# Router logits of the last chunk from gated and xn with combined weights, and the last attention step's orders on VectorE and ScalarE

## The chip, the cores and the metric

One core of one Trainium2 chip runs the whole layer. The metric is the device time of one execution in microseconds (us), the median of several. Engine names in the rows: PE is TensorE, PEld its weight loads, DVE is VectorE, ACT is ScalarE, POOL is GpSimd, SP is SyncE, which here only issues transfers. A trailing q (SPq, POOLq) is the engine's sequencer.

## The reference

Two sequences of 1024 tokens, width D = 256 (2048 tokens in all). First a gated linear attention with 8 heads, in chunks of 128 tokens, then a mixture of 8 experts of width 512 with top-p routing:

```
x  = x + attn(layernorm(x))                     # o = normalised heads; y = (silu(g) * o) @ Wo
xn2 = layernorm(x)                              # over D, eps 1e-5
probs = softmax(xn2 @ router_w.T)               # 8 experts
w = probs, kept from the largest down while the sum ahead is <= 0.9, else 0
out = x + sum over e of w[:, e] * ((silu(xn2 @ gate_w[e].T) * (xn2 @ up_w[e].T)) @ down_w[e].T)
```

With mu the mean over D, layernorm is (x - mu) / sqrt(var + eps). So the router's logits can be written as rstd2 * (x @ rw_mid), where rw_mid is the router's weight with its mean over D taken off, and x of the second norm is the sum of the layer's input and y, so x @ rw_mid = input @ rw_mid + (silu(g) * o) @ (Wo @ rw_mid).

## The kernel before

**Attention.** The sequences are cut into 8 chunks; one step handles chunk n of both sequences (2 x 128 tokens, NB = 2). Steps are a software pipeline: step n attends chunk n, projects chunk n+1 (`project`), and finishes chunk n-1 (`finish`): output projection, residual, second norm, its transpose and its router logits. Step -1 only projects. Steps 2 to 5 of VectorE and ScalarE (2 to 6 of TensorE) are a hardware loop, the others are written out. Each engine has its own program with its order written by hand (`pe_step`, `vec_step`, `act_step`); they meet in semaphores alone.

The finishing of chunk i: `gated` = normed * gate_silu (VectorE), `project_out(i)` (TensorE, 8 matmul records), `residual(i)` (VectorE: x2 and its sum), `squares2` and `row_scale` (ScalarE: rstd2), `normalise2(i)` (VectorE: x2n, which SyncE also stores as `token_rows`), `turn_x2(i)` (TensorE: transpose into pX), `take_x2T(i)` (ScalarE: copy to x2nT), `route(i)` (TensorE: logits, 4 matmuls with 8 columns, 8 records), `take_logits(i)` (VectorE).

**The last step (n = 7).** It projects nothing and finishes chunks 6 and 7 one after the other. The router's first part (`route_parts[0]`, chunks 0 to 4) is ranked meanwhile: comparisons on VectorE (L629), three products on GpSimd (L288 to L292), then `route_keep(0)`, `count_kept(0)`, `route_slots(0)`, `route_places(0)` and `mark_columns`. `split_lo(0, 0, m)` makes the low half of a third m of expert 0's weights (wlo, L580) from `split_hi` (whi, L347) and the loaded weights.

**Between attention and experts.** The router's second part (chunks 5 to 7) runs as one chain from the last logits: `route_shift(1)` (L608), exponentials, ranks, `route_keep(1)` (keep, then wts), `count_kept(1)` on TensorE, `route_slots(1)` (L656), tile and place marks, `build_list(0)` on TensorE, `write_list`, `next_gather` (idx_g, L899). Then GpSimd gathers the first block's rows by two indirect transfers (L304), VectorE takes them and the experts begin. Before the first gather GpSimd waits for SyncE's stores: all x2, all rows, and the four stores of wts (L230). SyncE issues in program order: x2 and rows of chunks 6 and 7, wts of part 0, wts of part 1, and then, after a wait for three `wlo_d`, the loads of expert 1 (`load_expert(1)`, L205, three of 512 KB).

`keep_clock(m)` issues m matmuls of 128x128 (two records each) whose result nobody reads. It stands in TensorE's program wherever it would else be idle.

**Experts.** Blocks of 256 tokens, 25 of them here; TensorE does three products for each high and low half (L1262 to L1264, L1297 to L1299).

## Time and profile before

| | us |
|---|---|
| median of 3 runs | 426.47 (426.42 to 428.88) |
| the profiled execution | 424.82 |
| its span, first to last instruction | 423.1 |
| mean granted TensorE clock | 0.979 |
| PE busy in the span | 393.5 (93%) |
| DVE / ACT / POOL busy | 270.5 / 205.0 / 151.2 |
| store of a chunk's x2n, issue to landing, median | 2.2 |
| twelve keep_clocks from 154.44, nearly all at granted clock 0.50 | 5.20 |
| ten keep_clocks from 160.19, at granted clock 1.00 | 2.48 |

All rows below come from the profiled execution and have its times, in us from the start of the span. The median of the runs is 1.65 us above that execution.

### The profile page before, as it was taken

What the parts mean: (1) busy time and instruction counts of PE and PEld (TensorE: products, weight loads), DVE (VectorE), ACT (ScalarE), POOL (GpSimd) and SP (SyncE); (2) the same over time, 40 slices, a digit from 0 to 9 for tenths busy, and PEclk for the clock granted to TensorE, in tenths of its full rate; (3) what the DMA queues carried; (4) which work ended last, traced back from release to release, by engine and by line L of the source; (5) the groups of instructions that cost most, each with busy time, mean ns of one, the idle gap of its engine ahead of it and who ended that gap; (6) DMA issues with size and microseconds to landing.
All of it is one profiled execution on the core that took longest, in us unless ns stands there. A gap on an engine that the chain in (4) does not pass through costs nothing.

```text
span 423.1 us, 9161 instructions
## 1 busy us (share of the span) xinstructions
PE 393.5 (93%) x3209; PEld 352.6 (83%) x3210; DVE 270.5 (64%) x602; ACT 205.0 (48%) x431; POOL 151.2 (36%) x137
## 2 busy tenths in 40 slices
PE   7989999999998787699999999999999999999970
PEld 6866777777776587699999999999999999999970
DVE  3697786686778766476675684775575684574330
ACT  1558657656665340254544554643543654543430
POOL 4000000000002102326555564566466554665553
PEclk9999999999999979899999999999999999999996
DMA  6700010110100025116428237265227346243331
GB/s 185 279 1 27 25 51 8 42 50 0 50 29 21 26 81 165 51 41 162 101 45 214 43 76 203 45 162 101 39 43 212 55 82 182 48 61 56 57 63 29
DMA packets 29196, 33.92 MB, mean 80 GB/s; under 512 B 5926, under 2 KB 23280, under 8 KB 29168
## 3 DMA queue, kind: packets, MB, share of 16 engines
q0 software_dynamic: 9888, 13.39, 18.3%
q1 hardware_dynamic: 17296, 19.08, 13.4%
q10 hardware_dynamic: 1984, 1.08, 0.9%
q8 instruction: 17, 0.28, 0.3%
q14 instruction: 11, 0.09, 0.1%
HBM read 23.33 MB, written 10.95 MB: 81 GB/s over the span
## 4 chain that ended last, share of the span: by engine, by line
PE 82%; DVE 7%; ACT 3%; issue 3%; DMA 2%; POOL 1%; POOLq 1%; DVEq 0%; ACTq 0%
PE pS L1262 7%; PE pQG L1014 7%; PE pS L1263 6%; PE pS L1264 6%; PE pVY L1014 6%; PE pVY L1297 5%; PE pQG L1262 5%; PE pQG L1263 5%; PE pQG L1264 5%; PE pVY L1299 5%; PE pVY L1298 5%; PE pS L1053 4%; PE pZ L1014 3%; PE pX L1284 3%; PE pO L1116 2%
## 5 line engine op out<-in xcount | busy, mean ns | idle before, releaser
L316 POOL DMA_INDIRECT out_dram<-ybuf,idx_s x50 | 84.2, 1684 | 63.3 <-ACT ybuf L536 51.3
L304 POOL DMA_INDIRECT xg<-token_rows,idx_g x56 | 57.9, 1035 | 72.0 <-issue 36.2
L1262 PE MATMUL pS<-xhi,whi 128*128 128x256 f32 x200 | 59.5, 298 | 2.3 <-DVE xlo L931 1.7
L1297 PE MATMUL pVY<-whi,hhi 128*128 128x256 f32 x200 | 59.1, 296 | 0.6 <-DVE hlo L956 0.6
L1263 PE MATMUL pS<-xlo,whi 128*128 128x256 f32 x200 | 57.0, 285 | 0.0
L1264 PE MATMUL pS<-xhi,wlo 128*128 128x256 f32 x200 | 56.7, 284 | 0.0
L1262 PE MATMUL pQG<-xhi,whi 128*128 128x256 f32 x200 | 56.4, 282 | 0.0
L1263 PE MATMUL pQG<-xlo,whi 128*128 128x256 f32 x200 | 56.3, 282 | 0.0
L1299 PE MATMUL pVY<-whi,hlo 128*128 128x256 f32 x200 | 56.3, 282 | 0.0
L1298 PE MATMUL pVY<-wlo,hhi 128*128 128x256 f32 x200 | 56.3, 281 | 0.0
L1264 PE MATMUL pQG<-xhi,wlo 128*128 128x256 f32 x200 | 56.1, 280 | 0.0
L526 ACT ACTIVATE hhi<-hid 128x512 fp32r<-128x512 f32 x50 | 31.4, 628 | 43.2 <-DVE hid L951 43.0
L288 POOL TENSOR_TENSOR ties<-ties,earlier 128x640 f32<-128x640 f32 x1 | 1.5, 1543 | 127.5 <-DVE ties L629 127.5
L956 DVE TENSOR_TENSOR hlo<-hid,hhi 128x512 fp32r<-128x512 f32 x50 | 34.4, 688 | 19.0 <-ACT hhi L526 18.9
L1262 PEld LDWEIGHTS pS<-xhi,whi 128*128 128x128 f32 x200 | 38.3, 192 | 7.1 <-DVE xlo L931 5.4
L1297 PEld LDWEIGHTS pVY<-whi,hhi 128*128 128x128 f32 x200 | 37.7, 189 | 0.8 <-DVE hlo L956 0.8
L1263 PEld LDWEIGHTS pS<-xlo,whi 128*128 128x128 f32 x200 | 38.4, 192 | 0.0
L1264 PEld LDWEIGHTS pS<-xhi,wlo 128*128 128x128 f32 x200 | 38.3, 192 | 0.0
L1298 PEld LDWEIGHTS pVY<-wlo,hhi 128*128 128x128 f32 x200 | 37.7, 189 | 0.0
L1299 PEld LDWEIGHTS pVY<-whi,hlo 128*128 128x128 f32 x200 | 37.7, 188 | 0.0
L1262 PEld LDWEIGHTS pQG<-xhi,whi 128*128 128x128 f32 x200 | 37.6, 188 | 0.0
L1263 PEld LDWEIGHTS pQG<-xlo,whi 128*128 128x128 f32 x200 | 37.6, 188 | 0.0
(186 smaller groups left out, 826.0 us busy)
## 6 DMA issues: line engine op xcount, KB each, us to landing
raw<-in_L_ffn_gate_w_dram SPq DMA_DIRECT2D x8, 512.0 KB, 3.9
raw<-in_L_ffn_up_w_dram SPq DMA_DIRECT2D x8, 512.0 KB, 5.1
raw<-in_L_ffn_down_w_dram SPq DMA_DIRECT2D x8, 512.0 KB, 6.1
out_dram<-x SPq DMA_DIRECT2D x7, 256.0 KB, 2.1
token_rows<-x2n SPq DMA_DIRECT2D x7, 256.0 KB, 2.2
xs<-in_L_attn_x_dram SPq DMA_DIRECT2D x2, 768.0 KB, 7.6
xg<-token_rows,idx_g POOLq DMA_INDIRECT x56, 2.9
out_dram<-ybuf,idx_s POOLq DMA_INDIRECT x50, 3.8
```

The lines of the kernel that those rows point to most:

```text
L304: e.indirect_dma_start(out=xg[:, u, :], out_offset=None, in_=rows[:, :], in_offset=bass.IndirectOffsetOnAxis(ap=idx_g[:, u:u + 1], axis=0) ...
L316: e.indirect_dma_start(out=sums[:, :], out_offset=bass.IndirectOffsetOnAxis(ap=idx_s[:, u:u + 1], axis=0), in_=ybuf[:, u * D:(u + 1) * D], ...
L526: e.activation(hhi[h][:], hid[h][:], ACT.Copy).then_inc(S[f"hhi_d{h}"], 1)
L956: e.tensor_tensor(hlo[h][:], hid[h][:], hhi[h][:].bitcast(F32), ALU.subtract).then_inc(S[f"hlo_d{h}"], 1)
L1014: last = e.matmul(dst, lhs(k), rhs(k), start=(k == 0), stop=(k == KD - 1))
L1053: last = e.matmul(to[:, u, r], k_inv[rows_of, b, :], q_pair[rows_of, :, b, :], start=True, stop=True, skip_group_check=True)
L1262: e.matmul(out_c, whi[q][:, w], xhi[:, x], start=(k == 0), stop=False)
L1263: e.matmul(out_c, whi[q][:, w], xlo[:, x], start=False, stop=False)
L1264: last = e.matmul(out_c, wlo[q][:, w], xhi[:, x], start=False, stop=(k == KD - 1))
L1297: e.matmul(y, hhi[h][:, x], whi[q][:, w], start=opens, stop=False, skip_group_check=True)
L1298: e.matmul(y, hhi[h][:, x], wlo[q][:, w], start=False, stop=False, skip_group_check=True)
L1299: last = e.matmul(y, hlo[h][:, x], whi[q][:, w], start=False, stop=ends, skip_group_check=True)
```

## The change

1. TensorE, between step -1 and step 0: three fewer `keep_clock`, then `wo` is transposed (4 transposes) and the router weight's mean is taken with a matrix of 1/D; ScalarE copies the transposed wo (`woT`), VectorE subtracts the mean (`rw_mid`). After step 0 TensorE multiplies the two into `wo_rw` (4 matmuls of 8 columns), which VectorE copies in step 0. The first third of expert 0's weights is split after step 0 instead of before it (both engines). After step 1 VectorE makes `std_last`. GpSimd has one more memset at its start.
2. Step 6 on VectorE: the second comparison comes ahead of `take_logits(5)`; the product `gated` of chunk 6 moves into step 7, behind the two masks.
3. Step 7: `out_squares` ahead of `gate_sigmoid` on ScalarE; on VectorE the reduction of `route_keep(0)` becomes `route_before(0)` between `gate_argument` and `silu`; `split_lo(0, 0, 2)` leaves the step and stands behind `starts`, ahead of `mark_tiles(1)`; `mark_columns` is done in two halves; x2nT of chunk 6 is copied by VectorE.
4. The logits of chunk 7: instead of transpose, copy and `route(7)`, TensorE does `lg_y` = gated @ wo_rw right behind `project_out(7)` and `lg_x` = xn @ rw_mid behind it; VectorE scales lg_x by std_last, adds lg_y and multiplies by rstd2. `normalise2(7)` (only for the stored rows) moves behind `route_keep(1)`. `keep_clock` is 0, 3, then 10 and 8 where it was 4, 3, then 12 and 10.

```diff
@@ -68,7 +68,8 @@
         head_means = sb("head_means", [P, KD, H])
-        rw_sb = sb("rw_sb", [P, KD, E])
+        rw_sb = sb("rw_sb", [P, KD, E]); rw_mid = sb("rw_mid", [P, KD, E]); wo_rw = sb("wo_rw", [P, KD, E]); woT = sb("woT", [P, KD, D]); mean_mat = sb("mean_mat", [P, P])
+        std_last = sb("std_last", [P, NB]); lg_x = sb("lg_x", [P, NB, E]); lg_sum = sb("lg_sum", [P, NB, E])
         ident = sb("ident", [P, P]); upto = sb("upto", [P, P])
@@ -131,7 +132,7 @@
-            "wkg_ps wkg_d head_means_d wv_d "
+            "wkg_ps wkg_d head_means_d wv_d mean_mat_d woT_ps woT_d rw_mean_ps rw_mid_d wo_rw_ps wo_rw_d std_last_d lg_y_ps lg_x_ps lg_x_d lg_sum_d "
@@ -164,6 +165,8 @@
         scores_last = pQG[:].rearrange("p (u r l i) -> p u r l i", u=2, r=2, l=2)
+        pWoT = pO[:].rearrange("p (k n) -> p k n", k=KD); pMean = pVY[:, 0:E]; pWoRw = pZ[:, 400:400 + KD * E].rearrange("p (k c) -> p k c", k=KD)
+        pLgY = pGate[:, 0:NB * E].rearrange("p (b c) -> p b c", b=NB); pLgX = pGate[:, NB * E:2 * NB * E].rearrange("p (b c) -> p b c", b=NB)
         pOut = pO[:].rearrange("p (l b i) -> p l b i", l=2, b=NB)
@@ -247,6 +250,7 @@
             e.memset(state[:], 0.0).then_inc(S["const"], 1)
+            e.memset(mean_mat[:], 1.0 / D).then_inc(S["mean_mat_d"], 1)
             e.wait_ge(S["filled"], 4)
@@ -460,15 +464,13 @@
                     split_hi(0, 0, 2)
+                    out_squares()
                     gate_sigmoid()
-                    out_squares()
                     out_scale()
...
                         row_scale(i)
-                    take_x2T(prv)
-                    take_x2T(n)
                     return
@@ -498,8 +500,10 @@
             input_scale(2, stat_parts[2])
+            e.wait_ge(S["woT_ps"], 1)
+            e.activation(woT[:], pWoT, ACT.Copy).then_inc(S["woT_d"], 1)
+            act_step(0, True, True, False, scale=(3, stat_parts[3]))
             split_hi(0, 0, 0)
-            act_step(0, True, True, False, scale=(3, stat_parts[3]))
             split_hi(0, 0, 1)
@@ -641,10 +645,14 @@
-            def route_keep(part):
+            def route_before(part):
                 c = route_parts[part]
...
                 e.tensor_reduce(before[:, c], ranks_before[:, c], AX.X, ALU.add).then_inc(S["before_d"], 1)
+
+
+            def route_keep(part):
+                c = route_parts[part]
                 e.wait_ge(S["before_d"], part + 1)
@@ -765,33 +773,49 @@
-                def gate_out():
+                def normalise_out():
                     e.wait_ge(S["out_rstd_d"], n + 1)
                     e.tensor_tensor(normed[:].rearrange("p l n -> p (l n)"), pO[:], out_rstd[:].rearrange("p l n -> p (l n)"), ALU.mult).then_inc(S["normed_d"], 1)
-                    e.wait_ge(S["normed_d"], n + 1)
-                    e.wait_ge(S["gate_silu_d"], n + 1)
-                    if finish:
-                        e.wait_ge(S["y_ps"], prv + 1)
+
+                def gate_product(i):
+                    e.wait_ge(S["normed_d"], i + 1)
+                    e.wait_ge(S["gate_silu_d"], i + 1)
+                    if not count(i):
+                        e.wait_ge(S["y_ps"], i)
                     e.tensor_tensor(gated[:], normed[:], gate_silu[:], ALU.mult).then_inc(S["gated_d"], 1)
...
                     mask(1)
+                    gate_product(prv)
                     gate_argument()
+                    route_before(0)
                     silu()
-                    split_lo(0, 0, 2)
                     route_keep(0)
-                    gate_out()
+                    normalise_out()
+                    gate_product(n)
                     residual(prv, pVY)
+                    route_slots(0)
+                    route_places(0)
                     residual(n, pQK)
                     normalise2(prv)
-                    route_slots(0)
-                    route_places(0)
-                    normalise2(n)
+                    e.wait_ge(S["lg_x_ps"], 1)
+                    e.wait_ge(S["std_last_d"], 1)
+                    e.tensor_tensor(lg_x[:], pLgX, std_last[:].unsqueeze(2).broadcast_to([P, NB, E]), ALU.mult).then_inc(S["lg_x_d"], 1)
                     e.wait_ge(S["slot_parts_d"], 2)
+                    half = route_parts[0].stop // 2
+                    mark_columns(0, 0, half)
+                    e.wait_ge(S["x2nT_ps"], prv + 1)
+                    e.wait_ge(S["lg_ps"], prv)
+                    e.tensor_copy(x2nT[:].rearrange("p k n -> p (k n)"), pX[:]).then_inc(S["x2nT_d"], 1)
+                    e.wait_ge(S["lg_x_d"], 1)
+                    e.wait_ge(S["lg_y_ps"], 1)
+                    e.tensor_tensor(lg_sum[:], pLgY, lg_x[:], ALU.add).then_inc(S["lg_sum_d"], 1)
+                    mark_columns(0, half, half)
                     take_logits(prv)
-                    mark_columns(0, route_parts[0].start, route_parts[0].stop)
-                    take_logits(n)
+                    e.wait_ge(S["lg_sum_d"], 1)
+                    e.wait_ge(S["rstd2_d"], n + 1)
+                    e.tensor_tensor(logits[:, NB * n:NB * n + NB, :], lg_sum[:], own(rstd2, n)[:].unsqueeze(2).broadcast_to([P, NB, E]), ALU.mult).then_inc(S["lg_d"], 1)
                     return
@@ -817,15 +841,19 @@
                 gate_lower()
+                if attend and count(n):
+                    e.wait_ge(S["wo_rw_ps"], 1)
+                    e.tensor_copy(wo_rw[:], pWoRw).then_inc(S["wo_rw_d"], 1)
                 if route:
...
                     route_compare(0, ALU.is_equal)
+                    route_compare(0, ALU.is_gt)
                 if finish:
...
                 if attend:
-                    gate_out()
-                if route:
-                    route_compare(0, ALU.is_gt)
+                    normalise_out()
+                    if not route:
+                        gate_product(n)
             normalise_chunk(0, 0)
@@ -845,12 +873,15 @@
             input_stats(stat_parts[2])
-            split_lo(0, 0, 0)
+            e.wait_ge(S["rw_mean_ps"], 1)
+            e.tensor_tensor(rw_mid[:], rw_sb[:], pMean.unsqueeze(1).broadcast_to([P, KD, E]), ALU.subtract).then_inc(S["rw_mid_d"], 1)
             e.wait_ge(S["rstd_d"], 3)
             vec_step(0, True, True, False, ahead=True, look=stat_parts[3])
+            split_lo(0, 0, 0)
             split_lo(0, 0, 1)
...
             e.wait_ge(S["rstd_d"], 5)
+            e.scalar_tensor_tensor(std_last[:], mean_var[:, :, NCH - 1, 1], EPS, rstd[:, :, NCH - 1], ALU.add, ALU.mult).then_inc(S["std_last_d"], 1)
             with e.Fori(2, NCH - 2) as n:
@@ -861,7 +892,9 @@
             route_rank(1)
+            route_before(1)
             route_keep(1)
+            normalise2(NCH - 1)
             route_slots(1)
@@ -913,6 +946,7 @@
             e.tensor_copy(starts[:, 1:E + 1], src[:]).then_inc(S["starts_d"], 1)
+            split_lo(0, 0, 2)
             e.wait_ge(S["starts_d"], 2)
@@ -1078,6 +1112,8 @@
                         e.wait_ge(S["lg_d"], n - 1)
+                    elif not count(n):
+                        e.wait_ge(S["wo_rw_d"], 1)
                     for b in range(NB):
@@ -1175,16 +1211,21 @@
                     project_out(prv, pVY)
+                    count_kept(0)
                     e.wait_ge(S["masked_d"], NB * n + NB)
                     project_out(n, pQK)
-                    count_kept(0)
-                    keep_clock(4)
+                    e.wait_ge(S["wo_rw_d"], 1)
+                    for b in range(NB):
+                        last = proj(pLgY[:, b, :], lambda k: gated[:, k, b * P:(b + 1) * P], lambda k: wo_rw[:, k, :])
+                    last.then_inc(S["lg_y_ps"], 1)
+                    e.wait_ge(S["rw_mid_d"], 1)
+                    for b in range(NB):
+                        last = proj(pLgX[:, b, :], lambda k: xnT[:, k, b * P:(b + 1) * P], lambda k: rw_mid[:, k, :])
+                    last.then_inc(S["lg_x_ps"], 1)
                     e.wait_ge(S["out_log_d"], n + 1)
                     turn_x2(prv)
+                    keep_clock(3)
                     route(prv)
-                    turn_x2(n)
-                    keep_clock(3)
-                    route(n)
                     return
@@ -1229,23 +1270,36 @@
             pe_step(-1, False, True, False)
-            keep_clock(8)
+            keep_clock(5)
             e.wait_ge(S["w_o"], 16)
             e.wait_ge(S["w_r"], 16)
+            for kd in range(KD):
+                for ki in range(KD):
+                    last = e.transpose(pWoT[:, kd, ki * P:(ki + 1) * P], wo[:, ki, kd * P:(kd + 1) * P], ident[:])
+            last.then_inc(S["woT_ps"], 1)
+            e.wait_ge(S["mean_mat_d"], 1)
+            e.wait_ge(S["v_d"], 1)
+            proj(pMean, lambda k: mean_mat[:], lambda k: rw_sb[:, k, :]).then_inc(S["rw_mean_ps"], 1)
             pe_step(0, True, True, False)
+            e.wait_ge(S["woT_d"], 1)
+            e.wait_ge(S["rw_mid_d"], 1)
+            e.wait_ge(S["z_low_d"], 2)
+            for ki in range(KD):
+                last = proj(pWoRw[:, ki, :], lambda k: woT[:, k, ki * P:(ki + 1) * P], lambda k: rw_mid[:, k, :])
+            last.then_inc(S["wo_rw_ps"], 1)
             pe_step(1, True, True, True)
...
             pe_step(NCH - 1, True, False, True)
-            keep_clock(12)
+            keep_clock(10)
             count_kept(1)
-            keep_clock(10)
+            keep_clock(8)
...
                 e.wait_ge(S["tile_ids_d"], ei + 1)
-                e.wait_ge(S["place_hot_d"], 2 * ei + 2)
+                e.wait_ge(S["place_hot_d"], 2 * ei + 3)
                 for t in range(NT):
...
                 last.then_inc(S["list_ps"], 1)
```

## Rows read from the trace of the kernel before

**Rows 1.** Busy time by stretch: stretch, length, PE, PEld, DVE, ACT, POOL, clock, DMA

```profile
37.00:50.00 13.00, 13.00 (x93) 9.82 (x93) 12.03 (x34) 8.31 (x23) 0.00 (x0) 1.00 0.12 42
180.00:423.00 243.00, 229.15 (x1956) 223.86 (x1955) 145.37 (x280) 111.85 (x219) 135.50 (x100) 0.98 0.42 92
```

**Rows 2.** Chain that ended last, step 7: start, length, engine, what, line, count

```profile
135.90 2.26 DVE masked L703 x2
138.17 1.54 DVE sigm L728
...
140.27 0.59 ACT out_sq L430
...
140.90 1.14 PE pX L1147 x2
...
143.44 0.70 DVE normed L770
...
145.01 1.98 PE pQG L1014 x8
...
147.01 0.79 DVE xn L676 x4
...
148.02 1.10 ACT sq L364 x4
...
149.83 0.61 ACT x2nT L378
...
150.48 1.06 PE pZ L1014 x8
...
152.87 1.74 PE pZ L1014 x8
...
154.83 0.21 DVE logit_max L608
```

**Rows 3.** Timeline of TensorE and GpSimd, start of step 7

```profile
134.36 0.60 PE L1053 MATMUL pQG<-q_pair,k_inv 32*128 32x256 f32 x4
...
137.60 1.54 POOL L292 TENSOR_TENSOR ranks_before<-ranks_before,probs 128x640 f32<-128x640 f32 x1
```

**Rows 4.** Line 667 alone: mark_columns, ns min/median/max

```profile
L667 DVE TENSOR_TENSOR place_hot<-place_i,iota_b x16: 950/1225/1481, 151.7 to 339.7; 128x1024 f16<-128x1024 f16 x8, 128x1024 f16<-128x1024 int32 x6, 128x1280 f16<-128x1280 int32 x1, 128x768 f16<-128x768 int32 x1
```

**Rows 5.** Chain that ended last, from the second part's slots to the first rows

```profile
160.38 0.20 DVE slot_i L656
...
164.13 0.18 DVE idx_g L899
...
166.88 3.45 DMA xg<-token_rows,idx_g
```

**Rows 6.** Timeline of SyncE: last store of wts, first load of expert 1

```profile
160.34 0.49 SPq L230 DMA_DIRECT2D token_rows<-wts  x1
...
161.16 0.40 SPq L205 DMA_DIRECT2D raw<-in_L_ffn_gate_w_dram  x1
```

**Rows 7.** Timeline of TensorE and ScalarE, steps 0 and 1; brackets: idle before, releaser

```profile
23.59 1.10 PE L1014 MATMUL pZ<-xnT,wkg 128*128 128x256 f32 x4 [1.03 <-DVE state L715]
...
36.39 0.43 PE L1083 MATMUL pZ<-v,k_end 128*32 128x64 f32 x16 [0.44 <-ACT k_end L392]
...
35.03 1.04 ACT L347 ACTIVATE whi<-raw 128x1024 fp32r<-128x1024 f32 x1
```

**Rows 8.** Line 304 at 195.7 us alone: one gather, its issue and its landing

```profile
L304 POOL DMA_INDIRECT xg<-token_rows,idx_g x1: 986/986/986, 195.7 to 195.7; - x1
...
DMA to landing us min/median/max: 4.7/4.7/4.7
```

**Rows 9.** Timeline of SyncE at that time

```profile
195.76 0.37 SPq L205 DMA_DIRECT2D raw<-in_L_ffn_gate_w_dram  x1
```

**Rows 10.** Busy time by stretch, as rows 1: the list stage

```profile
153.00:155.00 2.00, 2.00 (x10) 2.00 (x11) 0.56 (x3) 0.00 (x0) 0.00 (x0) 0.50 0.04 8
167.00:171.00 4.00, 0.57 (x6) 0.41 (x5) 1.19 (x3) 0.00 (x0) 1.51 (x1) 1.00 0.26 70
```

## The prediction

> **What bounds the kernel now.** I read the busy time by stretch first. In an attention step TensorE is busy the whole 13.00 us of 13.00, in the experts 229.15 of 243.00 [rows 1]. So in both what counts is when TensorE gets in, and every shift ahead of a stretch passes through it. Between them lies a stretch of some 35 us, from step 7 to the first expert block, that no engine fills; there I read the chain of waits. Its path in step 7 goes masks, gate argument, squares, variance, normed, project_out(7), residual(7), squares of x2, then transpose, copy, logits of 6, transpose, logits of 7, and the second routing part starts at 154.83 [rows 2]. From there a single chain on VectorE leads to the first gather. Below, times are on the clock of the kernel before, so that a difference is the gain or loss.
>
> **Step 7 up to the residual.** The masks stand behind a comparison and a product that now go elsewhere (into idle time in step 6, and behind the masks), so they start when the scores are there. The last scores end at 134.36 + 0.60 = 134.96 [rows 3], the first mask's about 0.4 earlier: masks from 134.6, and with 2.26 for both [rows 2] done at 136.85 instead of 138.16, a gain of 1.3. Next comes a hold. GpSimd's third rank product ran 137.60 to 139.14 [rows 3], and the gate argument beside it took 1.54, ending at 139.71 = 139.14 + 0.57 [rows 2], which is about what it needs by itself: it waited for GpSimd. With the comparison given earlier, GpSimd is done near 138.0; but now gated(6), also a product of two SBUF tiles, waits there first, then the argument: done at 139.2, only 0.5 earlier. That would cost the gain, if the squares still stood behind the sigmoid. They no longer do: they start when the second mask's product is done, 137.7 instead of 140.27, the variance (1.14) ends at 139.5 instead of 142.04. The sigmoid (0.6) runs until 139.9, and the two ScalarE steps for out_rstd, 142.04 to 143.44 = 1.4 [rows 2], follow it: normed starts at 141.2 instead of 143.44. Gain 2.25 up to here, bounds 1.6 (GpSimd gets the port before the comparison) and 2.4. project_out(7) goes from 145.01 to 142.75, residual(7) from 147.01 to 144.75 [rows 2].
>
> The hold agrees with the Trainium skill, "SBUF — State Buffer", section "Who interferes with whom": a VectorE instruction with two SBUF inputs contends with a GpSimd instruction that reads SBUF, and the later one waits in full. By that rule the masks (one input in PSUM) pass freely, as they did.
>
> **The logits.** Removed from the path: transpose and copy of chunk 7, a keep_clock, and route(7), which at half clock took 1.74 [rows 2]. Added on TensorE behind project_out(7): two products like route, each between 0.8 and 1.06 (the second is the product at 150.48) [rows 2], done at 146.4 to 146.8. rstd2 of chunk 7 is ready at 144.75 + 1.0 (residual and mean) + 1.65 (1.10 of squares [rows 2] and two small steps) = 147.4. Neither is what ends last now: chunk 6 still takes the old way, and its copy now stands in VectorE's program. VectorE: residual(7) and mean until 145.75; normalise2(6), about 0.7, until 146.4; lg_x scaling 0.2; half of the marks, 640 columns: between 768 columns in 0.95 and 1280 in 1.48 [rows 4] the slope is 1.04 ns, so 0.82, until 147.3; the copy, taken like ScalarE's 0.61 [rows 2], up to 0.7, until 148.0. route(6) 1.06 until 149.15, behind it two small VectorE steps, and the maximum starts at 149.5 instead of 154.83: gain 5.3 (bounds: 4.0 with the port lost and route(6) at half clock; 5.6).
>
> **From there to the first gather.** The chain to keep is the same. Then normalise2(7) stands in front of route_slots(1). I price it like the residual's two passes, 0.79 [rows 2]; it lies beside a TensorE step of 0.5, and wts hides some: loss 0.1, at most 0.3. route_slots(1) goes from 160.38 to 155.2, idx_g from 164.13 to 159.0 [rows 5].
> SyncE: the store of rows 7 was issued long before; now it waits for that normalise2, at 155.2, and all four wts stores stand behind it. In the old run the last of them was issued at 160.34 [rows 6], right behind wts; now five are in a row at 0.4 to 0.5 each, the last at about 157.1, and a store lands some 2 us later (2.2 for a chunk's rows in the table): 159.1. GpSimd waits for it before its first gather, and idx_g is ready at 159.2. A tie: 0.1, at most 0.5.
>
> **Early part.** Before step 0: three keep_clocks less, four transposes and a narrow product more; TensorE starts step 0 0.2 later, but it has to wait there for state anyway (idle 1.03 [rows 7]). A split on ScalarE (1.04 [rows 7]) is replaced by a 0.6 copy, a VectorE split is gone: project_z about 0.5 earlier. After step 0: wo_rw 0.8 to 1.06 on TensorE, and two splits in a row on ScalarE ahead of k_end, where TensorE already stood idle 0.44 [rows 7]: k_end is 1.04 later less the 0.5 gained, the update 0.4 to 0.5 later. VectorE is 0.7 later into step 1, and 12.03 of 13.00 busy [rows 1], so it gives no more back: 0.5, and 0.1 for the memset in front of everything. Loss 0.6, bounds 0 and 1.2. The wait for wo_rw on VectorE stands in front of normed, which waits 1.4 for ScalarE there: hidden, and if not, up to 0.5 (in the bound).
>
> **The load behind the gather.** split_lo(0, 0, 2), some 1.2 us, leaves step 7 (already counted) and stands behind starts. It fills time in which VectorE waits for the gather, so it costs nothing there. But it is the third wlo_d, for which SyncE holds the loads of expert 1. They were issued from 161.16 [rows 6], 5.7 before the second gather (166.88), whose landing took 3.45 [rows 5]. Now starts is ready at about 160.4, the split ends at 161.6, the loads go out at 161.65, and the second gather at 161.6. That meeting is in the trace: a gather at 195.7 [rows 8] and a load at 195.76 [rows 9], with 4.7 to landing. TensorE waits for just this gather. 4.3 to 4.7 in place of 3.45: loss 1.1, bounds 0 (the 3.45 itself had a slow issue in it) and 1.3.
>
> **TensorE's clock.** Granted 0.50 in 153 to 155, after a stretch of short products with gaps, and back to full after some us of keep_clock; full through 167 to 171 with 0.57 busy of 4.00 [rows 10], down right behind it. So it went down from 2.4 to 1.2 GHz after both kinds of stretch. In the new kernel TensorE ends its ten keep_clocks at 151.5 and has nothing until keep at 154.6. If it falls there, eight keep_clocks take 3.4 instead of 1.9 (twelve took 5.20 at half, ten 2.48 at full clock, in the table) and stand in front of build_list until 158.4, where 157.5 was wanted, and the list is slower too: 1.4. If not, 0. Neither row decides; I take 0.6.
>
> **Sum.** -5.3 + 0.1 + 0.1 + 0.6 + 1.1 + 0.6 = -2.8. Against the profiled execution 424.82 - 2.8 = 422.0; the median of the runs lies 1.65 higher: 423.7.
>
> **Rivals.** (a) No meeting of gather and load, and the clock stays up: -5.3 + 0.8 = -4.5, 422.0. For it: the clock survived 3.4 us of idling. Against: the split's end and the second gather fall within 0.1 us of each other. (b) The clock falls already at the 8-column products, and TensorE runs from 146 through the list and longer into the first block at 1.2 GHz: route(6) +0.7, list 1.4 instead of 0.6, and up to 1.7 in the first block (3.4 us more at half rate): -2.8 + 3.2 = +0.4, 426.9. It ends slower than before only if the half-rate work on the path grows by more than 5.6 us (each costs half of itself, against 2.8). For it: row 153 to 155 followed just such products. Against: TensorE has smaller gaps in 137 to 147 than before. Slower by over 1% would need 14 us of it. (c) The change doesn't do what it says: the last logits still wait for something of x2, here rstd2(7) or a late lg_x. By the times above they have 1.5 to 2 us of room; if lost, the gain shrinks by 1: 424.7. (d) The moved split starves the first gathers: a product of two SBUF inputs beside gathers being issued on GpSimd. As a mechanism of this kernel: the second gather's issue waits for the rest of the split or the marks, as the argument waited 0.9 for GpSimd: -2.8 + 0.9 = -1.9, 424.6. The Trainium skill, "SBUF — State Buffer", section "Who interferes with whom", infers that such a product does not hold up descriptor writing, since it takes only the read side; by that rule (d) has no cost.
>
> **How the numbers follow.** Forecast 0.52, (a) 0.18, (b) 0.12, (c) 0.06, (d) 0.08, something else 0.04, mostly slower. A measurement of this kernel tells about 1%, 4.3 us, from no change. Faster by over 1% means below 422.2: all but a bit of (a), and the low edge of the forecast: 0.22. Slower by over 1%: 0.04. The forecast's own bounds, with the port, the tie and the clock, are 421.9 to 425.5; with half of (a) below, 421.3 to 425.8.
>
> **What the profile after would show.** The maximum (`logit_max`) 5.3 earlier against the start of step 7's scores; out_sq before the sigmoid; gated(6) lengthened beside GpSimd; the last logits' releaser being route(6) and not rstd2; step 1's update 0.5 later; the last wts store landing within 0.5 us of idx_g; the second gather 4.3 or more; the granted clock in 152 to 158. The prediction is wrong if the step's path hangs elsewhere than on VectorE's order, if the gather lands in 3.0, or if the clock's stretch is longer than assumed.

## The result and the profile after

The changed kernel runs in 424.27 us (median of 13 executions, 423.48 to 426.22), the kernel before in 426.42 (13, 424.67 to 429.11): ratio 0.9939, 95% interval 0.9914 to 0.9963. That is 2.2 us or 0.6% faster; the interval leaves out 1, so the gain is real but small. The profiled execution took 424.73 (span 423.0) where that of before took 424.82 (span 423.1): profile against profile, almost nothing was gained. Both facts have to be explained. Neither profiled execution is typical of its kernel: counting all executions timed in this document, only 4 of 93 of the kernel before were faster than its own, and 15 of 22 of the changed kernel.

The busy time by stretch (stretch, length, PE, PEld, DVE, ACT, POOL, clock, DMA) answers to [rows 1]: TensorE is still what the attention steps and the experts are bound by.

```profile
37.00:50.00 13.00, 12.95 (x105) 9.89 (x106) 12.80 (x35) 8.45 (x23) 0.00 (x0) 1.00 0.12 40
180.00:423.00 243.00, 229.00 (x1953) 223.79 (x1952) 145.14 (x278) 111.59 (x218) 137.17 (x100) 0.98 0.42 92
```

The chain of waits in step 7 answers to [rows 2]:

```profile
136.48 1.22 DVE masked L711
137.69 1.50 DVE gated L785
139.20 0.61 DVE sigm L736
...
140.37 0.68 ACT out_rstd L460
...
141.73 0.70 DVE normed L778
...
143.29 3.66 PE pQG L1048 x24
147.07 0.73 DVE place_hot L675
147.80 0.69 DVE x2nT L810
148.54 1.47 PE pZ L1048 x8
...
150.32 0.21 DVE logit_max L612
```

The timelines of TensorE, GpSimd, ScalarE and VectorE in that step, for [rows 3, 4]:

```profile
133.76 0.70 PE L1087 MATMUL pS<-q_pair,k_inv 32*128 32x256 f32 x4
...
137.10 1.54 POOL L296 TENSOR_TENSOR ranks_before<-ranks_before,probs 128x640 f32<-128x640 f32 x1
...
138.46 0.60 ACT L434 ACTIVATE out_sq<-pO 128x512 f32<-128x512 f32 x1 [1.90 <-PE pO L1152]
...
147.07 0.82 DVE L675 TENSOR_TENSOR place_hot<-place_i,iota_b 128x640 f16<-128x640 int32 x1
...
150.03 0.17 DVE L701 COPY logits<-pZ 128x16 f32<-128x16 f32 x1 [0.73 <-PE pZ L1048]
```

Step 7's scores start at 133.76 where they started at 133.05. Counted from them, `normed` starts after 7.97 us (before 10.39) and `logit_max` after 16.56 (before 21.78): 5.22 earlier. The last logits were released by route(6), the old way of chunk 6 (last row), and by nothing of chunk 7.

From there to the first expert product, the chain of waits ([rows 5]), SyncE and VectorE ([rows 6]):

```profile
155.89 3.57 PE pS L1053 x16
159.46 0.40 PE pZ L1304 x16
...
160.59 0.18 DVE idx_g L932
...
163.33 5.83 DMA xg<-token_rows,idx_g
...
169.19 0.45 DVE xcur L960
...
169.77 1.10 PE pX L1338 x4
...
172.36 0.55 PE pS L1316
```

```profile
156.47 2.21 SPq L233 DMA_DIRECT2D token_rows<-wts  x4
163.37 0.40 SPq L208 DMA_DIRECT2D raw<-in_L_ffn_gate_w_dram  x1
...
161.89 0.19 DVE L948 CAST starts<-tiles_f 128x8 int32<-128x8 f32 x1
...
161.99 1.21 DVE L584 TENSOR_TENSOR wlo<-raw,whi 128x1024 fp32r<-128x1024 f32 x1
```

The split ends at 163.20, the loads of expert 1 go out at 163.37, 0.04 behind the second gather, and that gather needs 5.83 to landing instead of 3.45. The early part, for [rows 7], and the clock by stretch, for [rows 10] (eighth figure of a row):

```profile
23.23 1.10 PE L1048 MATMUL pZ<-xnT,wkg 128*128 128x256 f32 x4 [0.77 <-DVE state L723]
...
34.66 1.99 ACT L351 ACTIVATE whi<-raw 128x1024 fp32r<-128x1024 f32 x2
...
36.98 0.43 PE L1119 MATMUL pZ<-v,k_end 128*32 128x64 f32 x16 [0.59 <-ACT k_end L396]
```

```profile
153.00:155.00 2.00, 1.46 (x7) 1.16 (x6) 1.90 (x4) 0.00 (x0) 0.00 (x0) 0.50 0.00 0
155.00:160.00 5.00, 4.50 (x41) 4.47 (x42) 3.26 (x13) 0.00 (x0) 0.00 (x0) 0.57 0.37 66
167.00:171.00 4.00, 1.09 (x4) 0.71 (x4) 0.51 (x2) 0.11 (x1) 0.49 (x1) 0.50 0.66 234
```

The gain, followed through the two profiled executions (start times in us):

| mark | before | after | difference |
|---|---|---|---|
| step 7's first scores | 133.05 | 133.76 | +0.71 |
| `logit_max` | 154.83 | 150.32 | -4.51 |
| second gather | 166.88 | 163.33 | -3.55 |
| its rows used (`xcur`) | 170.35 | 169.19 | -1.16 |
| first expert product | 173.07 | 172.36 | -0.71 |
| block 1's first product | 183.02 | 182.67 | -0.35 |
| end | 423.1 | 423.0 | -0.1 |

So 4.5 us were there when the second routing part began. The gather took back 2.4. Nearly all the rest went to TensorE at half clock: at the list, at the transposes (1.09 instead of 0.63), and in the first block, where it stayed down from 166 to 176 (before from 173).

### The profile page after: what moved, and what is told of

Same layout as the page of the kernel before. It is cut to its first block, busy times and chain, and to the rows that moved or that the text cites. A ratio compares the mean times of both kernels' runs of the same rounds, so it can differ in the third digit from the quotient of the medians.

```text
span 423.0 us, 9166 instructions
## 1 busy us (share of the span) xinstructions
PE 394.7 (93%) x3207; PEld 354.5 (84%) x3208; DVE 271.2 (64%) x609; ACT 204.5 (48%) x430; POOL 152.8 (36%) x138
## 4 chain that ended last, share of the span: by engine, by line
PE 84%; DVE 5%; issue 3%; DMA 2%; ACT 2%; POOL 1%; POOLq 1%; DVEq 0%; ACTq 0%
PE pS L1316 7%; PE pQG L1048 7%; PE pVY L1048 6%; PE pS L1318 6%; PE pS L1317 6%; PE pVY L1351 5%; PE pQG L1316 5%; PE pQG L1317 5%; PE pQG L1318 5%; PE pVY L1353 5%; PE pVY L1352 5%; PE pS L1087 4%; PE pZ L1048 3%; PE pS L1053 3%; PE pX L1338 3%
## 5 line engine op out<-in xcount | busy, mean ns | idle before, releaser
L320 POOL DMA_INDIRECT out_dram<-ybuf,idx_s x50 | 85.3, 1706 | 57.9 <-ACT ybuf L540 45.9
L1318 PEld LDWEIGHTS pQG<-xhi,wlo 128*128 128x128 f32 x200 | 37.6, 188 | 0.0
```

Source lines behind the costliest of these rows:

```text
L320: e.indirect_dma_start(out=sums[:, :], out_offset=bass.IndirectOffsetOnAxis(ap=idx_s[:, u:u + 1], axis=0), in_=ybuf[:, u * D:(u + 1) * D], ...
L1318: last = e.matmul(out_c, wlo[q][:, w], xhi[:, x], start=False, stop=(k == KD - 1))
```

## The experiments

Twelve runs, four in each of three groups, each group on its own chip. The kernel before had medians of 427.73, 427.01 and 428.64 beside them, each time from a lowest value near 424.7 to one near 429.1: it is the mix that differs, and the ratios (to the kernel before, with a 95% interval) carry that. I therefore read each profile for its mechanism and compare medians mainly within a group. The changed kernel itself was timed beside the third group only; where a run of the other two is compared with it, the comparison is across chips.

**Loads of expert 1 behind the first gather.**

```
+            e.wait_ge(S["gathered"], 32)      # SyncE, ahead of the loop of loads
```

> The changed kernel with one wait more: SyncE starts the loads of expert 1 only when the first block's two gathers have landed; the split stays where the change put it. If the loads lengthened the second gather (5.83 us to landing in the changed kernel), it lands in 2.6 to 2.9 here, the first expert product starts some 3 us earlier, and the time falls by 2 to 3 us against the changed kernel's 424.3 (ratio to the kernel before near 0.988), unless the later loads make expert 1 wait. If the split and the marks on VectorE beside GpSimd's issuing lengthened it, it stays at 5 to 6 and the time at 424.3.

Measured: 422.89 (7 executions), ratio 0.9906 (0.9871 to 0.9941). The chain of waits of this kernel:

```profile
163.19 2.95 DMA xg<-token_rows,idx_g
...
168.74 5.54 DMA xg<-token_rows,idx_g
```

The second gather lands in 2.95; the first expert product starts at 169.33, 3.0 earlier than in the changed kernel. Then the second block's gather (168.74) meets the loads (issued from 166.45) and takes 5.54, and block 1 starts at 181.16, only 1.5 earlier. The meeting is shown, and that it moved. The split of expert 0 still ran beside the gathers (161.85 to 163.06): it is not what slowed them.

**Two of the three loads earlier.**

```
+            e.wait_ge(S["wlo_d"], 2); load_expert(1, (0, 1))
+            e.wait_ge(S["wlo_d"], 3); load_expert(1, (2,))
```

> The changed kernel, but two of the three loads of expert 1 (gate and up weights) go out as soon as two splits are done, that is right behind the stores of wts; only the third waits for the moved split. If it is the meeting of the loads' beginning with the second gather that counts, whatever their size, it lands in 4.3 to 5; if it is the amount in flight behind it, in 3 to 3.5, since only 512 KB start beside it. The rival (VectorE's split beside GpSimd) says 5 to 6, as in the changed kernel. Time 422.5 to 424.

Measured: 423.96 (8), ratio 0.9909 (0.9875 to 0.9943). Loads out at 160.54, 161.08 and 164.89, the second gather (164.99) 4.02 to landing: less data issued beside it, less delay. That lies between the two forecasts, 3 to 3.5 for the amount in flight and 4.3 to 5 for the meeting of the starts, so this run does not decide between them; VectorE's split, with 5 to 6, is ruled out.

**Two filler pairs instead of eight ahead of the list.**

```
-            keep_clock(8)
+            keep_clock(2)                      # between count_kept(1) and build_list
```

> The changed kernel with 2 in place of 8 clock-keeping products between the second count and the list. In the changed kernel's profile they ran at half clock until 159.46, 1.05 us after VectorE's marks were ready. If they stand on the path, the list starts with the marks here, and a run whose clock is down gains 0.9 to 1.1 us, one whose clock is up nothing: median 0.4 to 0.6 lower. Rival: the longer idle lets the clock fall more often or for longer, the first block then starts colder and gives it all back: 424.3 or up to 1 us more.

Measured: 424.06 (11), ratio 0.9922 (0.9895 to 0.9948). The list no longer waits, and the next releaser shows up in the chain, the store of the table:

```profile
158.18 1.81 DMA token_rows<-wts
...
161.01 1.16 POOL xg L308
```

The first gather is 0.86 earlier: that was the price of the fillers at half clock. In the profile the gain lasts to the end (422.0 against 423.0), but the median moved by only 0.2. The mean clocks show why that may be: none of its eleven executions is over 0.974, while 12 of 22 of the changed kernel are at 0.982 or 0.983. Fewer fillers helped where the clock was down anyway, and it seems to be down in more executions.

**The early part alone**, on the kernel before (combined weights, their products, both splits behind step 0; logits as before).

> The kernel before with the change's early part alone (transposed wo, mean, rw_mid, wo_rw, first split moved behind step 0); nobody uses wo_rw, the last step and everything behind it are as before. The profiles say that this part puts steps 2 to 7 0.7 us later, which nothing gives back: ratio 1.001 to 1.003, and the scores of step 7 0.6 to 0.8 later than before. Rival: the clock's phase against the list stage matters more than 0.7 us, and the ratio is anywhere within 0.997 to 1.004.

Measured: 427.39 (12), ratio 1.0013 (0.9988 to 1.0038). Scores of step 7 at 133.57, so 0.52 later (0.6 to 0.8 was expected); `normed` 10.39 behind them, as before.

**Loads behind the gathers of both first blocks** (`gathered` >= 64 in place of 32).

> The changed kernel with the loads of expert 1 held until the gathers of the first two blocks have landed. With the loads behind one block's gathers the first expert product came 3.0 us earlier, but the meeting only moved on: the second block's gather took 5.54 to landing, VectorE waited for it inside the first block, and block 1 started just 1.5 earlier. If that is the whole story, the second block's gather lands in under 3 here, block 1 starts 2.5 to 3 earlier than in the changed kernel, and the median is 1 to 1.5 below the run with one gather: 421.4 to 422. Rival: the loads come so late that ScalarE's splits for expert 1 wait for them in block 0, and block 1 is as late or later; then 423 or more.

Measured: 427.38 (12), ratio 0.9997 (0.9968 to 1.0026): a miss, 421.4 to 422 was expected, and on the side of the rival (423 or more). Both gathers are short (2.90 and 2.75), but now the third load is late. Chain of waits, and TensorE's timeline:

```profile
175.05 7.08 DMA raw<-in_L_ffn_down_w_dram
```

```profile
185.07 0.58 PE L1317 MATMUL pS<-xhi,whi 128*128 128x256 f32 x1 [4.73 <-DVE xlo L966]
```

ScalarE's split of the third weight waits 5.6 for it, VectorE's low half and `xlo` stand behind, and TensorE idles 4.73. Behind so long a pause the clock also falls (184 to 188), another 1.2.

**The orders alone**, on the kernel before (masks, squares and gate argument as changed; early part and logits as before).

> The kernel before with the change's orders alone (comparison and gated(6) moved, squares ahead of the sigmoid, second count between the two output products, third split behind starts); both chunks' logits the old way, normalise2(7) and its store where they were, nothing of the early part. If the orders bring the stretch up to residual(7) and the combined weights the rest, project_out(7) starts 2.3 to 2.5 earlier than in the kernel before (measured from the scores of step 7) and the second routing part also 2.3 to 2.6, not 5.2; and the second gather meets the loads as in the changed kernel (4.7 to 5.8 to landing), so the gain is 0.2 to 1.3: ratio 0.997 to 1.0. Rival: the orders alone bring 4 or more, since the old path for chunk 7 has slack; ratio 0.993.

Measured: 429.06 (12), ratio 1.0020 (0.9989 to 1.0051); 0.997 to 1.0 was expected. `normed` comes 7.96 behind the scores (135.95), as in the whole change, but `logit_max` 20.29 instead of 21.78: of the 2.4 gained, 0.9 is gone already (1.5 is left where 2.3 to 2.6 was expected), since TensorE is at half clock from 151 to 161 with 24 and 20 filler products on its list. The split is moved here too, and the meeting comes with it: second gather at 168.34, first load at 168.39, 5.79 to landing.

**Squares behind the sigmoid again**, in the changed kernel.

```
-                    out_squares()
                     gate_sigmoid()
+                    out_squares()
                     out_scale()
```

> The changed kernel with one edit undone: out_squares behind gate_sigmoid on ScalarE in the last step. The working says that without it the variance waits for the gate argument, which now stands behind gated(6) and GpSimd: out_sq at 140.4 instead of 138.5, normed 1.7 to 2.1 later, and the second routing part by as much: median 425.8 to 426.4. Rival: VectorE's order binds in that stretch anyway (keep, wts and the gate product stand in front of normed), and under 0.7 is lost.

Measured: 426.99 (12), ratio 0.9999 (0.9970 to 1.0028). ScalarE and VectorE in its timeline:

```profile
142.25 0.58 ACT L434 ACTIVATE out_sq<-pO 128x512 f32<-128x512 f32 x1
...
146.15 0.69 DVE L778 TENSOR_TENSOR normed<-pO,out_rstd 128x512 f32<-128x512 f32 x1 [2.77 <-ACT out_rstd L462]
```

`normed` is 10.50 behind the scores (135.65), against 7.97. Of the 2.53, 0.7 is the variance at half clock (1.85 instead of 1.14), 1.8 the order. The one swapped pair carries most of what the orders bring; the earlier masks carry some 0.6. The median is 2.8 over that of the changed kernel (on another chip), above the 425.8 to 426.4 expected, and the order explains 1.8 of it. Whether the half clock comes of the order, by TensorE's longer wait, or of this execution is not shown.

**Three mends together**: loads behind both gathers, two filler pairs, and the store of rows 7 behind those of the weights.

> The changed kernel with three mends together: loads of expert 1 behind the first two blocks' gathers; 2 clock-keeping products in place of 8 in front of the list; the store of chunk 7's rows behind the stores of wts instead of in front of them (with the few clock-keeping products the wts stores were what GpSimd waited for: landing at 159.99, first gather at 161.01). If the three waits are apart from each other, first gather at 160.5 or earlier, landing under 3, first expert product 3.7 to 4.2 earlier than in the changed kernel; median 420.3 to 421.3, ratio near 0.985. Rival: the clock takes back what the list gains, as when that edit stood alone (424.06 against 424.27): 421.5 to 422.

Measured: 427.63 (12), ratio 1.0012 (0.9984 to 1.0041). The late load (174.57, 7.39 to landing) and TensorE's idle time of 5.59 are those of the kernel above. Useful in it: the first gather stands 10.68 behind `logit_max`, which is also what it needs when the store releases it. So the list and the store, the two releasers of the first gather, end within 0.1 of each other. Against the expected 420.3 to 421.3 it is a plain miss.

The last four medians were higher than their parts gave, and three of these profiles (and one of the group before) show something new: project_out(0), at 38 us, in 3.3 to 3.5 us instead of 1.99. So I ran the changed kernel again beside the last three.

**The changed kernel again.**

> The changed kernel once more, beside the three below, because the last four kernels all came out 2 to 4 us longer than their parts gave, and all four profiles show TensorE at half its clock in one attention step (products of the output projection at 38.0 us in 3.3 us where the profiled execution of the changed kernel has 1.99). Theory A (where the clock falls differs from job to job and in this one half or more of the executions fall in step 1 as well, the cost being 1.4 to 2 us each time): median 425.5 to 427, and the profile shows the projection at 38 us in 3.2 to 3.5 us. Theory B (the last four kernels lost their time by their own edits): median 424.0 to 424.7 and ratio 0.992 to 0.995 as first timed.

Measured: 424.18 (9, 423.69 to 425.30), ratio 0.9920 (0.9889 to 0.9951), as at first. So the kernels above had lost their time by their own edits, so far as a run on another chip can tell; for the swapped pair 1 us of the 2.8 stays without a row. But this profile looks different from the first one of the same kernel. Its fillers at the start, busy time of 149 to 160, and chain:

```profile
5.96 5.49 PE L1053 MATMUL pS<-head_block,ident 128*128 128x128 f32 x24
```

```profile
149.00:160.00 11.00, 7.00 (x76) 6.49 (x75) 9.24 (x29) 1.70 (x3) 0.00 (x0) 1.00 0.23 55
```

```profile
159.00 1.80 DMA token_rows<-wts
```

The 24 first fillers take 5.49 (4.43 in the first profile), everything follows 1.21 later, and then the clock stays up through the whole list, `logit_max` comes 16.17 behind the scores and the first gather 10.70 behind that (11.55 at half clock, 10.59 in the kernel before). It ends at 422.6 where the first ended at 423.0.

**Loads behind the first gather, again.**

> The changed kernel with SyncE's loads of expert 1 behind the first block's gather, repeated beside the changed kernel itself. If the 2.9 us between a gather that meets the loads (5.8 to landing) and one that does not (2.95) reach the end only in part, because the second block's gather meets them instead: 1.2 to 1.7 us below the changed kernel of this job (block 1's first product was 1.5 earlier). If the whole reaches the end: 2.9 below. If the gather is not what bounds: within 0.5.

Measured: 423.43 (6), ratio 0.9893 (0.9855 to 0.9931). Landings 2.92 and 5.86, as in the first run of it, though this profiled execution had the early fall. TensorE's timeline:

```profile
38.12 3.39 PE L1049 MATMUL pVY<-wo,gated 128*128 128x256 f32 x8
```

Against the changed kernel on the same chip (424.18) the gain is 0.75, less than the 1.2 to 1.7 expected. Both runs of it pooled: 423.02 (13 executions). The changed kernel pooled: 424.22 (22). Difference 1.2, over different chips. So the wait is worth some 1 us, and the landing of 5.86 in the second block shows why it is not 3.

**The wait in step 1 filled.**

```
+                    if count(n - 1) and not count(n):
+                        e.wait_ge(S["v_d"], n + 1)
+                        keep_clock(1, pVY)     # TensorE, ahead of the update
```

> The changed kernel with one more pair of filler products (0.43 us at full clock) in front of step 1's update, inside TensorE's idle 0.59 us there. Theory A (that idle, longer by 0.15 than in the kernel before, lets the clock fall in step 1): no profile shows the projection at 38 us over 2.1 us, the executions are 1.4 to 2 us shorter where the changed kernel's fall there, so a median 1 to 2 us below it on the same chip. Rival (the fall in step 1 does not hang on this wait): same as the changed kernel within 0.5, with the projection as long as there.

Measured: 424.10 (7), ratio 0.9913 (0.9880 to 0.9946). No difference from the changed kernel in the median; a gain of 1 to 2 was expected if the fall in step 1 carried it. The fall is not free either: with the loads behind the first gather, the four executions at a mean clock of 0.976, one of them the profiled one above, took 423.8 to 424.8, the other nine 422.4 to 423.1. The changed kernel has 6 of 22 executions over 425, this one 0 of 7: too few to say that the filler removes the fall.

Nor does its profile say so, for the fourteen profiles of this document fall into three kinds, told apart by their first fillers:

| the 24 fillers from 5.9 us on | profiles | clock in 36 to 42 |
|---|---|---|
| 4.25 to 4.44 us | before, changed, loads behind the first gather, two filler pairs, early part alone | 1.00 |
| 4.83 to 5.12 us | two loads earlier, loads behind both gathers, squares behind the sigmoid, three mends, loads behind the first gather again | 0.72 |
| 5.49 us | orders alone, changed again, step 1 filled, three together | 1.00 |

The fall in step 1 stands in all five profiles of the second kind and in no other. The profile with the filler is of the third kind, where the changed kernel had no fall without it. What sets the kind at the start is open, but these fillers run before the steps that the edits change.

**Loads, fillers and step 1 together.**

> The changed kernel with three edits: SyncE's loads of expert 1 behind the first gather, two filler pairs in front of the block list instead of eight, and the filler pair in front of step 1's update. By the parts: 1.5 for the loads, 0.4 to 0.9 for the fillers ahead of the list (GpSimd then waits for the token table's stores until about 160.0), 0 to 2 for step 1: 2 to 4 us below the changed kernel of this job, ratio to the kernel before 0.984 to 0.990. If the idle left by the fewer fillers costs clock in the first block (first expert products at half clock up to 176 or later) the gain of that edit is gone: 1.5 to 3 below.

Measured: 425.02 (11), ratio 0.9926 (0.9899 to 0.9953), worse than the loads alone (423.43) and than the changed kernel beside it (424.18), where 2 to 4 less was expected. Busy time of two stretches of its profile:

```profile
158.00:165.00 7.00, 5.76 (x41) 5.79 (x42) 5.73 (x19) 0.00 (x0) 2.20 (x2) 0.54 0.31 57
179.00:186.00 7.00, 5.81 (x29) 5.51 (x28) 4.18 (x7) 2.18 (x3) 2.08 (x2) 0.51 0.08 21
```

The clock held to 158, so it fell later, a second time from 179, behind TensorE's 2.00 of waiting for block 0's `hlo`, now in block 1's products, which nothing hides: each takes 0.21 instead of 0.12. Block 1 starts 1.06 earlier than in the changed kernel beside it (181.00 against 182.06), and the kernel ends 0.8 later (423.4 against 422.6).

## Why the prediction was right, and where its steps were not

The time said was 423.7 and 424.27 was measured. That is in part luck: two errors of more than 2 us cancelled. From profile to profile -2.8 was said and -0.1 measured; from profile to median +1.65 was said and -0.46 measured.

**Right.** Step 7 and the logits: -5.3 said, -5.22 measured, with the mechanism step by step. The forecasts have to be put 0.7 later, since they were on the clock before the early part: out_sq at 138.46 for 138.4, `normed` at 141.73 for 141.9, project_out(7) at 143.29 for 143.45, `logit_max` at 150.32 for 150.2. That the order of squares and sigmoid matters is shown by swapping that pair alone. It does not take the hold of the gate argument off the path: the chain after still runs over `gated`, the argument and the sigmoid to `out_rstd` at 140.37. What it takes off is squares and variance behind them, now done at 140.23, just before the sigmoid. The held product was gated(6), as foreseen: 1.59 beside GpSimd's product, 0.69 alone. The early part cost 0.71 (said 0.6; 0.52 alone). The tie of the table's store with idx_g: said 0.1, and 10.70 against 10.59 at full clock. Split, loads and second gather meet as said (0.04 apart, said 0.05). The second gather's 161.6 in the forecast left out its own two terms for `normalise2` and the tie (0.1 each); with them the loads would have stood some 0.1 ahead of it, so an agreement to 0.01 is partly luck.

**Rivals.** That the last logits still wait for chunk 7's x2 (c): no, rstd2(7) was done at 147.96, two us before they were needed. That the moved split starves the gathers (d): no, the two are 1.46 apart with the split beside them, as in the kernel before (165.42 and 166.88). No meeting of loads and gather (a): no. Clock down from the 8-column products on (b): so in the first profiled execution, from 149 on, with route(6) at 1.45; not in the second. It is no property of the kernel but of the execution: of 22, 12 have a mean clock of 0.982 or 0.983 as the second profiled one has, and only 3 have 0.967 or 0.968 as the first.

**Wrong in size: the meeting.** The sum had 1.1, with 1.3 as its upper bound, taken from one meeting that took 4.7. It measured 2.38: 5.83 against 3.45, and 5.43 to 5.79 in five other profiles where the two meet, against 2.87 to 2.95 where they don't. The failing step was to take the gather of [rows 8] for the same situation. That row was no chance value: the kernel before has six such places, one for the loads of each of experts 2 to 7, with the second gather issued 0.10 ahead of the first load, at 195.66, 223.93, 252.16, 280.37, 318.29 and 346.50, and they landed in 4.7, 4.3, 4.6, 4.5, 4.6 and 4.5. One of them, with its load and its landing:

```profile
252.16 0.97 POOL L304 DMA_INDIRECT xg<-token_rows,idx_g  x1 [0.31 <-DMA out_dram<-ybuf,idx_s]
252.26 0.37 SPq L205 DMA_DIRECT2D raw<-in_L_ffn_gate_w_dram  x1
DMA to landing us min/median/max: 4.6/4.6/4.6
```

The changed kernel has four such, with landings of 4.5 and 4.6. At the first block the loads go out 0.04 or 0.05 behind the gather instead of 0.10, and it takes about 1 us more, in all six profiles where they meet there; with the first load 1.0 ahead, the changed kernel's gathers at 196.42 and 281.17 took 6.0. So the landing grows as the loads come earlier, up to some 1 us ahead. Whether the few hundredths alone make the difference at the first block is not shown. The Trainium skill, "DMA: Bandwidth & Descriptors", section "Queues, rings and completion order", says that each DMA engine takes turns between its queues and finishes a whole packet before it turns. The landings agree with that as a mechanism (5.83 with three loads of 512 KB beside the gather, 4.02 with the third issued 0.1 ahead of it and the other two 3.9 and 4.4 ahead); no run here shows the turns themselves.

**Wrong in extent: the clock.** The sum had 0.6 for the list. The list cost 0.85 where the clock fell, 0 where it did not, inside the 0 to 1.4 said. But the sum stopped at the gather. (The fall in the kernel before, put right behind 167 to 171 in the prediction, came at 173.) With the longer landing TensorE stood idle, its clock fell at 166, and it did the transposes and half of block 0 at 1.2 GHz: 0.46 and 0.36 more. Together with the gather's 1.28 and small terms (step 7 0.08, early part 0.11, list 0.16), that is the 2.45 between the forecast of -2.8 at the first block and the -0.35 found. Another 0.25 is lost from there to the end and was not followed.

**Wrong without notice: profile to median.** The prediction added 1.65, the distance of the kernel before's profiled execution from the median of the runs shown. For the changed kernel that distance was -0.46. The executions of one kernel spread by several us, in clusters that differ in mean granted clock, though not in its order. Before: 424.7 at 0.978, 425.7 at 0.974, 426.6 at 0.980, 427.9 at 0.974, and 428.6 to 429.1 at 0.967 to 0.969, the last with 11 of 20 executions in the third group. Its profiled execution was from the fastest cluster. The changed kernel has no such last cluster: 22 executions, none over 426.22. But the 2.15 between the medians is not mainly that cluster's share: with it left out, the other nine executions of before still have a median of 426.01, 1.74 over the changed kernel. Over all executions timed it is 427.71 (93) against 424.22 (22), and 425.85 without the cluster. So some 1.7 us separate the typical executions, and the last cluster widens the distance and the ratio's interval. No profile of a typical execution of before is on record to follow those 1.7 us through.

What makes that cluster is open. The profile that comes nearest to it, the orders alone (430.15, clock 0.960), has TensorE at half clock at 25 to 28, through the whole list and from 172 to 182. But no profile of the kernel before fell into the cluster, and which part of the change removes it is not settled: with the early part alone 11 of 12 executions lie within 426.88 to 427.98, with the orders alone 8 of 12 over 428.8. That points to the early part, by argument only. Against it: the swapped pair and the three mends contain the early part, and 3 of 12 executions of each lie over 428.5.

## What to carry to other kernels

A bulk load and a small gather that an idle engine waits for should not be issued together; but a load can be put off only as far as its own user allows, so follow all three loads to the split that needs them. One wait behind the first gather gave some 1 us, one behind the second lost 3. What such a meeting costs hangs on when the loads come: 4.3 to 4.7 in six places of one trace did not bound the seventh. When a shift changes where a filled engine idles, sum up to the first product that runs dense again, and give the step from one profiled execution to a median an uncertainty of its own.

## What the runs showed of the hardware

- Two executions of one and the same kernel had the clock at different levels in the same stretch (149 to 160: 0.53 and 1.00) and ended 0.4 us apart. They part in the very first fillers: 24 equal products from 5.96 on take 4.43 or 5.49. Over fourteen profiles these fillers take 4.25 to 4.44, 4.83 to 5.12 or 5.49, and only the five of the middle kind have the clock down in step 1.
- An indirect gather of the first two blocks took 2.75 to 2.95 us to landing where no load was issued near it. With loads issued 5.7 ahead it took 3.45, but its issue on GpSimd alone then took 1.63 instead of 1.04. With three loads of 512 KB it took 4.3 to 4.7 where the first was issued 0.10 behind it (six times in the kernel before), 5.43 to 5.83 at 0.04 or 0.05 behind (six profiles), 6.0 at 1.0 ahead (twice in the changed kernel), and 5.32 to 5.86 at 2.3 ahead (three profiles).
- Three such loads behind each other landed 3.9, 5.1 and 6.1 us after their issue (medians of eight in the kernel before), and 3.6, 6.1 and 7.1 with the loads behind both gathers.
